# Eight instead of four of thirteen tiles selected by TensorE in the first two batches of a step

## The edit

In steps two to six the first four tiles of batches zero and one are selected by TensorE too, so that it selects eight and GpSimd gathers five there. The two further one-hot matrices (`pick_x`) and chunk masks are made once, in step one. The further selections reuse the same four PSUM banks. For u = 0 all four precede the batch's usual four; for u = 1 they stand after the third `g_unit` of batch zero. `b2_row` becomes a view of `g_sb`, to make room.

```diff
+            def gathers(n, u, tiles):
+                pool.wait_ge(xs_copied, n + 1)
+                pool.wait_ge(idx_staged, n + 1)
...
+                    gathers(s * BATCHES, 0, dma_tiles(False)[NPE:])
+                    gathers(s * BATCHES + 1, 1, dma_tiles(False)[NPE:])
+                    with pool.Fori(1, ITERS) as j:
+                        for u in range(2):
+                            gathers(s * BATCHES + j * 2 + u, u, dma_tiles(False))
...
+            def select_extra(s, u):
+                n = s * BATCHES + u
...
+                for half in range(2):
+                    dve.wait_ge(order_fetch, reduced + half)
+                    for i in range(2):
+                        w = half * 2 + i
+                        dve.wait_ge(cand_made, fetched_too + (w + 1))
+                        nc.vector.tensor_tensor(
+                            kept[:, i, :, :], fetch_ps(w, False)[:, 0:LO_CH * D].rearrange("p (c i) -> p i c", i=D),
+                            chunk_mask_x[u][:, w, :].unsqueeze(1).broadcast_to([P, D, LO_CH]), ALU.mult)\
+                            .then_inc(cand_read, 1)
+                    dve.wait_ge(cand_read, fetched_too + (half * 2 + 2))
+                    nc.vector.reduce_sum(xg[u][:, half * 2:half * 2 + 2, :].rearrange("p t i -> p (t i)"),
+                                         kept[:, :, :, :].rearrange("p t i c -> p (t i) c"), AX.X)\
+                        .then_inc(order_fetch, 1)
...
+                    if not follows and not first:
+                        select_extra(s, u)
+                    select(s, n, u, 0, first, opens)
+                    wait_gathered(s, j, u, 0, first)
                     spread(u, 0)
...
+            picks_extra(0)
             turn(0, CH + 1, True, True)
...
             part_c(0, ITERS - 1)
+            picks_extra(1)
...
                     for q in range(3):
                         g_unit(n, u, q)
-                    if goes_on:
-                        fetch(n + 1, v, 0, False)
-                        fetch(n + 1, v, 1, False)
+                    opens = not follows and u == 0
+                    if opens:
+                        fetch_extra(s, 1, range(NPE))
+                    elif goes_on:
+                        fetch(n + 1, v, 0, False, s)
+                        fetch(n + 1, v, 1, False, s)
                     g_unit(n, u, 3)
                     if u == 0 and follows:
                         fold(m - 1)
                     g_unit(n, u, 4)
+                    if opens:
+                        fetch(n + 1, v, 0, False, s, True)
+                        fetch(n + 1, v, 1, False, s, True)
                     x_sums(n, u, m)
...
                 pe.wait_ge(parts_ready, s + 1)
                 pe.sem_inc(pe_passed, 1)
+                fetch_extra(s, 0, range(NPE))
                 for w in fetches(False):
-                    fetch(s * BATCHES, 0, w, False)
+                    fetch(s * BATCHES, 0, w, False, s, True)
```

More of the change, by code:

```diff
@@ L71 @@
 LO_CH = 13
-PICK_ROWS = BATCHES + 2
+PICK_ROWS = BATCHES + 4
+X_ROW = BATCHES + 2
 SLOT_FILL = ZERO // (TB * P // D) * (TB * P // D)
@@ L87, in fetched, with extra, extra_reduced @@
     return n * (NPE - SKIP) + (w - SKIP + 1) if first else n * NPE - (BATCHES * SKIP - w - 1)
+def extra(s, first, opens=False):
+    return 0 if first else s * (2 * NPE) - (NPE if opens else 0)
+def extra_reduced(s, first, opens=False):
+    return 0 if first else s * 4 - (2 if opens else 0)
 def fetches(first):
@@ L202, in build @@
         flag = sb("flag", [1, 1], I32)
-        b2_row = sb("b2_row", [1, D * D])
         dst_row_i = sb("dst_row_i", [1, P], I32)
@@ L225, in build @@
         g_sb = sb("g_sb", [K, D, 2 * TB, SLOTS])
+        b2_row = g_sb[0:1, :, :, :].rearrange("k i t r -> k (i t r)")[:, 0:D * D]
         xs_t = sb("xs_t", [P, ROWS2])
@@ L233, in build @@
         pick = [sb(f"pick{u}", [P, 2, NPE * P], F32R) for u in range(2)]
+        lo_x = sb("lo_x", [P, 2, NPE * P], BF16)
+        pick_x = [sb(f"pick_x{u}", [P, 2, NPE * P], F32R) for u in range(2)]
+        chunk_mask_x = [sb(f"chunk_mask_x{u}", [P, NPE, LO_CH]) for u in range(2)]
         chunk_mask = sb("chunk_mask", [P, NPE, LO_CH])
@@ L274, in build @@
         order_fetch = sem("order_fetch")
+        lo_x_in = sem("lo_x_in")
+        pick_x_ready = sem("pick_x_ready")
         order_c = sem("order_c")
@@ L395, in _, with load_extra @@
                 sp.dma_start(lo_now[u][:, :, :], lo_rows[:, u, :].partition_broadcast(P)).then_inc(lo_in[u], 16)
+            def load_extra(u):
+                sp.dma_start(lo_x[:, :, :], lo_rows[:, X_ROW + u, :].partition_broadcast(P)).then_inc(lo_x_in, 16)
+            load_extra(0)
             def load_picks(n, j, u):
@@ L414, in _ @@
                       .then_inc(eh_out[u], 16)
+            sp.wait_ge(pick_x_ready, 1)
+            load_extra(1)
             sp.wait_ge(eh_ready, BATCHES * 4 + 4)
@@ L475, in _ @@
             pool.iota(part_i[:, :], pattern=[[0, 1]], base=0, channel_multiplier=1).then_inc(consts, 1)
+            def gathers(n, u, tiles):
+                pool.wait_ge(xs_copied, n + 1)
+                pool.wait_ge(idx_staged, n + 1)
+                pool.sem_inc(pool_passed, 1)
+                for t in tiles:
+                    pool.indirect_dma_start(
+                        xg[u][:, t, :], None, table,
+                        bass.IndirectOffsetOnAxis(ap=idx_now[u][:, t:t + 1], axis=0))\
+                        .then_inc(gathered[u][int(t >= HALF)], 16)
             def step(s, needed=None):
@@ L480, in step @@
                 pool.sem_inc(pool_passed, 1)
[L481 to L492, removed]
+                if needed is None:
+                    with pool.Fori(0, ITERS) as j:
+                        for u in range(2):
+                            gathers(j * 2 + u, u, dma_tiles(True))
+                else:
+                    gathers(s * BATCHES, 0, dma_tiles(False)[NPE:])
+                    gathers(s * BATCHES + 1, 1, dma_tiles(False)[NPE:])
+                    with pool.Fori(1, ITERS) as j:
+                        for u in range(2):
+                            gathers(s * BATCHES + j * 2 + u, u, dma_tiles(False))
                 if needed is None:
@@ L733, in turn @@
                     g_out(n, u, 6)
-                    picks(n + 2, u, fetched(n, NPE - 1, False))
+                    picks(n + 2, u, fetched(n, NPE - 1, False) + extra(s, False, not follows and u == 0))
                 sum_out(m)
@@ L917, in _, with wait_gathered @@
                                                 ALU.max))
-            def wait_gathered(m, u, h, first):
+            def wait_gathered(s, j, u, h, first):
                 k = 16 * dma_count(h, first)
                 before = ITERS * (16 * dma_count(h, True) - k)
-                dve.wait_ge(gathered[u][h], m * k + k if first else m * k + (k + before))
+                per_step = ITERS * k - (16 * NPE if h == 0 else 0)
+                dve.wait_ge(gathered[u][h], j * k + k if first else s * per_step + j * k + (k + before))
             def spread(u, h):
@@ L936, in stage_idx, with select @@
                     .then_inc(idx_staged, 1)
-            def select(n, u, half, first):
+            def select_extra(s, u):
+                n = s * BATCHES + u
+                reduced = n * 2 + extra_reduced(s - 1, False) + 2 * u
+                fetched_too = fetched(n - 1, NPE - 1, False) + extra(s - 1, False) + NPE * u
+                for half in range(2):
[11 more added lines that the diff above has]
+                        .then_inc(order_fetch, 1)
+            def select(s, n, u, half, first, opens):
                 ws = [w for w in fetches(first) if w // 2 == half]
                 k, t = len(ws), PE_FROM + ws[0]
-                reduced = n * 2 + (half + 1)
+                reduced = n * 2 + (half + 1) + extra_reduced(s, first, opens)
                 if not isinstance(n, int) or n > 0 or half > 0:
@@ L945, in select @@
                 for i, w in enumerate(ws):
-                    dve.wait_ge(cand_made, fetched(n, w, first))
+                    dve.wait_ge(cand_made, fetched(n, w, first) + extra(s, first, opens))
                     nc.vector.tensor_tensor(
@@ L950, in select @@
                         .then_inc(cand_read, 1)
-                dve.wait_ge(cand_read, fetched(n, ws[-1], first))
+                dve.wait_ge(cand_read, fetched(n, ws[-1], first) + extra(s, first, opens))
                 nc.vector.reduce_sum(xg[u][:, t:t + k, :].rearrange("p t i -> p (t i)"),
@@ L979, in turn @@
                         part_c(s, j - 1)
-                    select(n, u, 0, first)
-                    wait_gathered(m, u, 0, first)
+                    opens = not follows and u == 0
[3 more added lines that the diff above has]
+                    wait_gathered(s, j, u, 0, first)
                     spread(u, 0)
-                    select(n, u, 1, first)
-                    wait_gathered(m, u, 1, first)
```

(46 more changed lines are left out.)

## The program it belongs to

```python
h = jnp.maximum(_layernorm(x, axis=-1), 0.0)
out = jax.nn.relu(h @ lin0_w.T + lin0_b); h = out
eh = jax.nn.relu(e_feat @ en1_w.T + en1_b)                 # edges x 128
w_e = (eh @ en2_w.T + en2_b).reshape(-1, D, D)
for _ in range(STEPS):                                     # 6
    msg = jnp.einsum('ei,eio->eo', out[src], w_e)
    agg = jax.ops.segment_sum(msg, dst, num_segments=n_nodes) + conv_bias
    m = jax.nn.relu(agg)
    h = _gru_cell(m, h, gru_wih, gru_whh, gru_bih, gru_bhh)
    out = h
return x + out
```

## Baseline

| what | before |
|---|---|
| median of 3 runs | 4595.68 us (4595.07 to 4596.53) |
| profiled execution | 4598.31 us, span 4596.5 us |
| TensorE / VectorE / ScalarE / GpSimd busy | 95% / 72% / 59% / 74% |
| mean granted TensorE clock | 0.971 |
| step six: first gather starts | 3849.20 us |
| step six: last gather starts | 4545.67 us |
| step six, 3848 to 3872 us: TensorE busy, granted clock | 17.36 of 24 us, 0.74 |
| step six, 3900 to 4000 us: TensorE busy, granted clock | 99.51 of 100 us, 1.00 |
| step six: TensorE's holes ahead of the first and of the fourth `g_unit` of batches zero and one | 4.80 us, 2.31 us |
| multiply of one tile's candidates by the mask (VectorE) | 586 ns |

### Profiler output for the unedited kernel

The page is one execution under the profiler, slowest core; times in us unless marked ns, Lnnn a source line. Parts: engine busy times, 40 slices in busy tenths (PEclk is TensorE's granted clock), DMA queues, the critical chain, the costliest instruction groups (busy, mean ns, idle before and its releaser), DMA issues.

```text
span 4596.5 us, 120108 instructions
## 1 busy us (share of the span) xinstructions
PE 4370.9 (95%) x40243; PEld 3890.2 (85%) x40243; DVE 3331.2 (72%) x5573; ACT 2694.4 (59%) x5233; POOL 3380.1 (74%) x3573
## 2 busy tenths in 40 slices
PE   7999999899999989999979999998999997999997
PEld 6999999788888878888868888877888886888886
DVE  7677776577777767777767777767777776777776
ACT  3666666466666546665646666655666664656664
POOL 5777777677777767777767777777777776777776
PEclk8999999899999989999989999999999998999998
DMA  4444444344444334444434444433444443444443
GB/s 105 113 118 118 118 118 116 98 112 114 117 112 111 100 87 119 111 112 116 115 74 111 117 115 111 112 91 104 111 111 113 118 111 75 120 109 113 111 112 85
DMA packets 339907, 500.51 MB, mean 109 GB/s; under 512 B 135898, under 2 KB 289308, under 8 KB 339880
## 3 DMA queue, kind: packets, MB, share of 16 engines
q1 hardware_dynamic: 189566, 436.55, 30.9%
q0 software_dynamic: 113920, 58.55, 10.4%
q10 hardware_dynamic: 36394, 5.07, 0.7%
HBM read 437.75 MB, written 62.13 MB: 109 GB/s over the span
## 4 chain that ended last, share of the span: by engine, by line
PE 35%; POOL 32%; issue 17%; DMA 7%; DVE 7%; ACT 1%; POOLq 1%; DVEq 1%; SPq 0%; ACTq 0%
POOL xg L489 30%; PE g_ps L1295 15%; DMA xg<-node_table,idx_now 6%; PE cand_ps L1279 6%; PE eh_ps L1261 4%; PE slot_bank L1332 3%; PE slot_bank L1312 3%; DVE xm L928 3%; POOL agg L503 2%; PE eh_ps L1279 1%; DVE xg L952 1%; PE slot_bank L1341 1%; ACT xs_in L637 1%; DVE kept L947 1%; PE cand_ps L1195 1%
## 5 line engine op out<-in xcount | busy, mean ns | idle before, releaser
L489 POOL DMA_INDIRECT xg<-node_table,idx_now x3410 | 3231.9, 948 | 1150.2 <-issue 1091.0
L1295 PE MATMUL g_ps<-xm,eh 128*128 128x224 f32 x9672 | 2198.7, 364 | 63.4 <-DVE xm L928 63.0
L1295 PEld LDWEIGHTS g_ps<-xm,eh 128*128 128x128 f32 x9672 | 1738.3, 191 | 232.7 <-issue 102.2
L655 ACT COPY g_sb<-g_ps 128x448 f32<-128x448 f32 (+1 forms) x2604 | 1328.3, 523 | 963.0 <-PE g_ps L1295 945.7
L928 DVE TENSOR_TENSOR xm<-xg,mask_bank 128x1344 f32<-128x1344 f32 x744 | 1241.1, 1668 | 564.2 <-DMA xg<-node_table,idx_now 555.8
L1279 PE MATMUL cand_ps<-h_parts,pick 128*128 128x416 f32 (+1 forms) x3224 | 816.4, 379 | 13.5 <-DVE kept L947 8.8
L952 DVE TENSOR_REDUCE xg<-kept 128x64 f32<-128x832 f32 (+1 forms) x744 | 732.1, 984 | 25.6
L947 DVE TENSOR_TENSOR kept<-cand_ps,chunk_mask 128x416 f32<-128x416 f32 x806 | 459.2, 586 | 328.5 <-PE cand_ps L1279 316.9
L1279 PEld LDWEIGHTS cand_ps<-h_parts,pick 128*128 128x128 f32 x3224 | 588.1, 191 | 24.1 <-issue 14.4
L1279 PE MATMUL eh_ps<-h_parts,pick 128*128 128x416 f32 (+1 forms) x2480 | 561.0, 369 | 31.9 <-DVE h_parts L890 31.9
L1332 PE MATMUL slot_bank<-g_sb,w_sb 128*32 128x182 f32 x11904 | 552.7, 321 | 5.0 <-ACT g_sb L655 5.0
(11 more groups left out here) (147 smaller groups left out, 1812.4 us busy)
## 6 DMA issues: line engine op xcount, KB each, us to landing
eh<-eh_rows SPq DMA_DIRECT2D x311, 832.0 KB
lo_now<-lo_rows SPq DMA_DIRECT2D x374, 256.0 KB
xg<-node_table,idx_now POOLq DMA_INDIRECT x3410
eh_rows<-eh SPq DMA_DIRECT2D x63, 832.0 KB, 3.7
attr<-attr_t SPq DMA_DIRECT2D x63, 214.5 KB
slot_rows<-slot_sb ACTq DMA_DIRECT2D x186, 22.8 KB
node_table<-mh SPq DMA_DIRECT2D x42, 64.0 KB
agg<-slot_rows,row_idx POOLq DMA_INDIRECT x150, 2.4
```

The lines of the kernel that those rows point to most:

```text
L489: pool.indirect_dma_start(xg[u][:, t, :], None, table, bass.IndirectOffsetOnAxis(ap=idx_now[u][:, t:t + 1], axis=0))\
L655: nc.scalar.copy(g_sb[:, :, t:t + k, :], g_ps[q % G_BANKS][:, 0:k * TC].rearrange("k (t i r) -> k i t r", i=D, r=SLOTS))\
L1295: last = nc.tensor.matmul(g_ps[q % G_BANKS][:, (t % 2) * TC:(t % 2 + 1) * TC], eh[u][:, t * K:(t + 1) * K], xm[u][:, t, :, :].rearrange("p ...
```

## Forecast, written ahead of the run

GpSimd's gathers were taken to bound steps two to six; 3.2 - 0.5 = 2.7 us a step kept, 13 us over five steps, less 1 to 3 us in step one, gave 4585 us (4568 to 4604 in 8 of 10).

## Timing with the edit

New time over old: 0.997, so close to no change.

| | before | after |
|---|---|---|
| median, 8 runs each | 4595.86 us | 4581.58 us (4578.81 to 4584.94) |
| ratio of the two, 95% interval | | 0.997 (0.9959 to 0.9981) |
| profiled execution | 4598.31 us | 4581.63 us |
| span of the profile | 4596.5 us | 4579.8 us |
| step six opens (`h_parts` ready) | 3849.45 us | 3836.68 us |

The kernel is 14.3 us faster. The gain is spread over the steps: from one `h_parts` to the next, steps two to five took 739.82, 740.17, 739.53 and 740.24 us before and 736.64, 737.12, 736.37 and 738.12 us after.

A forecast was written before the change was run, and what follows sets the result against it.

The forecast's parts named there:

- GpSimd sets the pace of steps two to six: Steps two to six: gathers follow one another with only 0.3 us of issue between; one costs 1.25 us, nine 11.2 us.
- Of 10 us a step only about 3.2 can be kept: Step six: batch two's copy ends at 3890.95 us, batch four's first gather is due at 3894.2; about 3.2 us kept.
- The copy of batch two ends 0.5 us later: Opening of steps two to six: 1.2 + 3.6 - 2.3 - 2.0 gives about 0.5 us later, leaving 2.7 us a step.
- VectorE's longer chain: Batches zero and one: four multiplies (0.59 us), two sums (0.98 us) more each; batch zero's first spread near 3859, not 3857.92 us.
- TensorE's four further fetches: Batch zero's turn on TensorE: four more fetches cost 3.6 us, priced like the later eight instructions (1.79 us).
- second hole: TensorE at the opening: its 2.3 us wait for gathers, one of two holes (4.8 and 2.3 us) that mostly close.
- the slow matmuls: TensorE behind the holes at the opening: some 2 us of slow matmuls go as the holes close.
- The new picks and masks in step one give back 1 to 3 us: Step one: making the new picks and masks takes 1 to 3 us back from the 13 us gained over five steps.
- The way to a slower time: Opening: no clock recovery, batch two's copy 5 us later; 2 us a step lost, 4606 us; slower by over 0.2%: 0.17.

## Review

### Why the prediction was right, and where it was not

The main cause of the measured 14.3 us: in steps two to six GpSimd's gathers, one every 1.249 us, set the length of the step. The change takes eight of them, 10.0 us, from each of five steps; GpSimd then stands 7.2 us of it at the opening, because a batch may be gathered only once ScalarE has copied the features of the batch two before it, and those copies come hardly earlier (the one of batch two 41.2 us behind the opening on average, 41.4 before). 2.8 us a step are left, 14 us in all. With the eight gathers put back and TensorE's and VectorE's new work left in, the kernel took 4598.3 us against 4596.7 before: without the shorter queue of gathers there is no gain.

- *GpSimd sets the pace of steps two to six.* Right. Before the change its longest idle time in the loop of step six was the 0.3 us of issue, and so it is after.
- *Of 10 us a step only about 3.2 can be kept, since the copy of batch two holds the gathers of batch four.* Near in size: 2.8 us were kept on average, 3.1 in step six, where 2.7 were forecast. GpSimd does not do all its standing at batch four, though: in step six 4.7 us ahead of batch two, 1.9 ahead of batch three, 0.3 ahead of batch four. The sum is the same, as the last of these waits fixes where it goes on from.
- *The copy of batch two ends 0.5 us later.* In step six it ended 0.3 us earlier: 41.2 us behind the opening, before the change 41.5. The single terms, from start to start in step six: VectorE's longer chain was to delay the first spread (its laying out of the features for TensorE) by 1.1 to 1.2 us and delayed it by 1.6 (10.06 us behind `h_parts` instead of 8.47). TensorE's four further fetches (its selections for batch one) were to cost 3.6 us and cost 3.6 (3851.68 to 3855.30 us). Its second hole, 2.3 us, closed as forecast; the first shrank from 4.80 to 2.66. The term that was mis-sized is the slow matmuls: forecast at 2.0 us, but what is left over to the 0.3 us earlier is 1.6 + 3.6 - 2.3 + 0.3 = 3.2 us. Most of it can be seen: the first twelve matmuls of `g_unit` took 3.85 us instead of 4.66, the eight in batch one 1.70 instead of 3.21. The reading from step six was also a lucky one: before the change that copy ended between 39.2 and 43.5 us behind the opening, step by step, with a mean of 41.4.
- *A term that the sum left out: the gather does not start as the copy ends.* The first gather of batch four started 0.8 us behind the end of the copy (3877.84 to 3878.65 us). The copy came 0.8 us sooner than forecast, which made up for it: that gather was forecast 42.0 us behind the opening and started at 41.97. That errors of both signs cancelled so closely was luck.
- *Slow matmuls go with the holes.* They did, and the clock came back: the granted clock of the first 48 us of step six rose from 0.85 to 0.90. At the opening, behind 6.46 us without a matmul, eight fetches took 3.03 us, and 1.62 us later in the same batch, near the ratio of the two levels, 1.2 and 2.4 GHz. The Trainium skill, "TensorE: Matmul & The Clock Gate", Part 1, names those two levels, the lower one behind idle time; the trace agrees with its 3.03 and 1.62 us. But this was no source of the gain by itself: with the gathers put back the clock stood at 0.90 too, and nothing was gained.
- *The new picks and masks in step one give back 1 to 3 us.* This term was not shown. The one-hot matrices took 0.75 and 0.81 us on VectorE, and step one was 853.3 us long before and 852.0 after in the two profiles. But in the profiles of the four other kernels, which make one or both of the matrices too, it was 852.5 to 856.1 us, so a cost of 1 to 3 us cannot be told from this scatter; with the eight gathers put back the kernel was 1.7 us slower than before, with an interval that includes no difference. If the term was nothing, it is about 2 of the 3.4 us between the 4585 us forecast and the 4581.6 measured.
- *The way to a slower time: the clock does not recover, and VectorE's longer chain delays the copy of batch two by 5 us.* It did not happen: the granted clock was 1.00 from 24 us behind the opening on, and the copy came no later. That a delay there costs what was feared is shown, though: with batch one's four further fetches issued twice, 3.1 us more on TensorE, the copy ended 44.1 us behind the opening on average instead of 41.2, and the kernel took 4597.1 us, with the gain gone.

What the prediction did not ask is whether both halves of the change are worth having. By the medians they are not: with the further tiles in batch zero alone the kernel took 4572.7 us (ratio to before 0.9946, interval 0.9929 to 0.9963). It saves 5 us of gathers a step and GpSimd stands 0.2. The full change's second half saves 5 us more of GpSimd's time, so that GpSimd comes to the copies 5 us sooner; and its fetches are 3.6 us of TensorE in front of the copies of batches one and two, which in step six end 3.5 us later than with batch zero alone (29.6 and 41.2 us behind the opening instead of 26.1 and 37.7). GpSimd stands 7.0 us longer. How much of the 3.5 us is VectorE's further selection for batch one was not tried apart. The two intervals (0.9959 to 0.9981 for the full change) overlap a little, and batch zero alone has only four runs, so the size of this difference, 9.6 us by the medians' gains, is less sure than the waits, which the traces show directly.

A reading aid: the end of a gather in the timeline is not the arrival of the rows that it fetches. Before the change the sixth gather of step six ended at 3856.50 us, and the spread that needed it began at 3857.92, released by the DMA. The Trainium skill says the same in "Perfetto Trace Analysis", section "DMA Instruction — SWDGE (GPSIMD)": the profiler's end marks the end of descriptor generation, not of the data's movement. The trace agrees, by 1.4 us here.

### What to carry to other kernels

Work taken off the engine that sets the pace shortens the kernel only up to the next buffer that this engine waits for: look up when that buffer comes free and how long after this the engine starts (0.8 us here), subtract, and only the rest is a gain. At the opening of a stage, where the pipeline is not yet full, an engine with holes may still have none to spare behind them; price what is moved to it there in front of that buffer's release. And try the halves of such a change alone, since the second can cost more than it saves.

### What the runs showed of the hardware that was not expected

The distance between gathers was not the same in all profiles. Its median was 1.249 us in the profiles of before, of the change and of the doubled fetches, and 1.252 us in the other three, throughout steps two to six. With some 2,770 gathers in those steps 0.003 us are 8 us, as much as the slow profiled execution of the kernel with batch zero alone lay above its median (4580.41 and 4572.72 us). As each kernel has one profile, the traces do not tell whether the distance belongs to the kernel or to the execution; that the three profiled executions with 1.252 us were 6 to 12 us above the medians of their kernels speaks for the execution. What sets it was not tried.
